# Score tiles in pairs, two tiles ahead into the next group, and one PSUM bank for all turned maxima

**Profiler page.** One profiled execution on the slowest core, in us unless ns is written; L12 is line 12 of the kernel. 1 busy time (PEld: TensorE's weight loads), 2 busy tenths in 40 slices (PEclk: granted clock), 3 DMA queues, 4 the chain that ended last, 5 costly groups with the idle time before them and its releaser, 6 DMA issues.

```text
span 152.5 us, 2388 instructions; the slowest of 8 cores (149.6 to 152.5 us)
## 1 busy us (share of the span) xinstructions
PE 142.3 (93%) x775; PEld 95.1 (62%) x775; DVE 112.2 (74%) x296; ACT 81.5 (53%) x159; POOL 87.6 (57%) x98
## 2 busy tenths in 40 slices
PE   7999899999999999998999999999999999999940
PEld 7879598988769787674433543444466666354730
DVE  0366999278998899989743988498859909598591
ACT  3122889130534344556568774877736397554801
POOL 3300629405053970000599999999999963987430
PEclk9999956999999999999999999999999999999999
DMA  4899999500036998028603880000000000000404
GB/s 77 173 320 321 301 306 317 194 9 0 0 78 144 208 210 193 1 68 203 152 1 111 195 182 6 1 1 0 1 1 6 0 0 0 0 4 0 140 0 138
DMA packets 10050, 15.49 MB, mean 102 GB/s; under 512 B 1333, under 2 KB 3637, under 8 KB 10038
## 3 DMA queue, kind: packets, MB, share of 16 engines
q1 hardware_dynamic: 10038, 15.34, 38.0%
HBM read 7.87 MB, written 1.05 MB: 58 GB/s over the span
## 4 chain that ended last, share of the span: by engine, by line
PE 59%; DMA 9%; DVE 9%; POOL 7%; ACT 7%; SPq 4%; issue 2%; POOLq 1%; DVEq 0%; ACTq 0%
PE s_ps L485 10%; PE av_ps L538 8%; DMA att<-in_xT 8%; PE st_ps L519 6%; PE s_ps L437 4%; PE st_ps L510 4%; POOL probs L1308 3%; PE work_ps L447 3%; PE misc_ps L437 3%; PE st_ps L394 3%; SPq L316 3%; DVE s_ps L1056 3%; PE work_ps L519 2%; PE work_ps L510 2%; PE work_ps L465 2%
## 5 line engine op out<-in xcount | busy, mean ns | idle before, releaser
L1308 POOL TENSOR_TENSOR probs<-probs 128x512 f32<-128x512 f32 x40 | 50.4, 1289 | 22.7 <-PE av_ps L538 21.7
L1056 DVE CUSTOM_DVE_ANT_0 s_ps<-s_ps,mask_q 128x512 f32<-128x512 f32 x64 | 44.1, 702 | 9.0 <-PE s_ps L485 8.9
L870 ACT ACTIVATE probs<-st_ps 128x512 f32<-128x512 f32 x50 | 28.7, 600 | 21.4 <-PE st_ps L519 14.6
L485 PE MATMUL s_ps<-k_stack,q_stack 96*128 96x512 f32 x64 | 26.8, 424 | 0.9 <-DVE row_max L1056 0.7
L519 PE MATMUL st_ps<-q_stack,k_stack 98*128 98x512 f32 x50 | 26.4, 541 | 0.1
L485 PEld LDWEIGHTS s_ps<-k_stack,q_stack 96*128 96x128 f32 x64 | 11.9, 188 | 13.7 <-DVE row_max L1056 8.8
L538 PE MATMUL av_ps<-probs,v 128*32 128x512 f32 x128 | 17.0, 604 | 0.0
L510 PE MATMUL st_ps<-mask_k,ident_bf 128*128 128x512 bf16 x35 | 13.6, 388 | 0.5 <-ACT xs L836 0.3
L519 PEld LDWEIGHTS st_ps<-q_stack,k_stack 98*128 98x128 f32 x50 | 9.7, 196 | 4.0 <-ACT st_ps L856 1.7
L510 PEld LDWEIGHTS st_ps<-mask_k,ident_bf 128*128 128x128 bf16 x35 | 3.4, 97 | 10.8 <-ACT probs L870 7.0
L870 ACT ACTIVATE probs<-work_ps 128x512 f32<-128x512 f32 x14 | 8.5, 606 | 2.4 <-PE work_ps L519 2.4
(11 more groups left out here) (215 smaller groups left out, 312.9 us busy)
## 6 DMA issues: line engine op xcount, KB each, us to landing
q_stack<-q_parts SPq DMA_DIRECT2D x24, 128.0 KB, 2.4
k_stack<-xs SPq DMA_DIRECT2D x24, 128.0 KB, 2.4
probs<-in_adjT SPq DMA_DIRECT2D x2, 1024.0 KB, 12.8
adj_in<-in_adj SPq DMA_DIRECT2D x2, 1024.0 KB, 14.9
att<-in_xT SPq DMA_DIRECT2D x2, 512.0 KB, 8.8
y<-in_x SPq DMA_DIRECT2D x2, 512.0 KB, 15.7
out_x<-out_sb SPq DMA_DIRECT2D x4, 256.0 KB, 2.2
w_in<-in_w SPq DMA_DIRECT2D x1, 256.0 KB, 3.4
```

What stands on the lines that cost most here:

```text
L485: pe.matmul(s_ps[:, tile % 2, :], q_stack[0:96, n, s, qt * P:(qt + 1) * P], k_stack[0:96, n, s, :], start=True, stop=True).then_inc(s_read ...
L870: act.activation(probs[:, buffer_of(n, g, kt), h4, :], st_ps_of(tile), ACT.Exp, scale=SCALE).then_inc(probs_ready, 1)
L1056: dve.tensor_tensor_reduce(s_ps[:, tile % 2, :], s_ps[:, tile % 2, :], mask_q[:, n, i % NT, :], 1.0, 2 * MASKED, ALU.add, ALU.max, row_max ...
L1308: last = pool.tensor_tensor(probs[:, first, h4], probs[:, first, h4], probs[:, other, h4], ALU.add)
```

**Starting point.**

| what | value |
|---|---|
| median of 3 runs | 153.41 us (lowest 153.3) |
| profiled execution, its time | 154.33 us |
| its span on the slowest core | 152.5 us |
| spans of the 8 cores | 149.6 to 152.5 us |
| PE busy | 142.3 us (93%) |
| DVE busy | 112.2 us (74%) |
| ACT busy | 81.5 us (53%) |
| POOL busy | 87.6 us (57%) |

**Task.**

```python
x = _layernorm(x + _L0_gnn_ref(x, L0_gnn_W, L0_gnn_a, adj))
q = (x @ Wq.T).reshape(b, n, NH, DK)      # k and v alike; NH = 8, DK = 32
scores = jnp.einsum('bqhd,bkhd->bhqk', q, k) / jnp.sqrt(jnp.float32(DK))
scores = jnp.where((adj != 0)[:, None, :, :], scores, -jnp.inf)
attn = jax.nn.softmax(scores, axis=-1)
c = jnp.einsum('bhqk,bkhd->bqhd', attn, v).reshape(b, n, h)
gate = jax.nn.sigmoid(jnp.concatenate([c, x], axis=2) @ Wg.T + bg)
x = _layernorm(x + gate * x + (1.0 - gate) * c)
```

**Change tried.** In the groups (0,1) and (1,0) the score tiles of the next group are issued as pairs, with at least about two other pieces of work between two pairs, instead of one before each transposed tile. They run two tiles further ahead: the first two tiles of group (1,0) are issued beside tiles 12 and 13 of group (0,0), and the first two of (1,1) near the end of (0,1). In both groups, and in (0,0), `attend_values` for key tile 2 and the second turn of the maxima now stand ahead of transposed tiles 14 and 15. All turned maxima use `misc_ps`, the bank of the row sums, where half of them used `s_ps` or `av_ps`, and the waits that kept those banks apart are dropped or moved. VectorE and ScalarE take the work in an order to match.

```diff
-        turned_ps = tuple((s_ps[:, 0, 0:P] if part > 1 else av_ps[:, 0:P]) if part % 2 else misc_ps[:, 0:P]
-                          for part in range(PARTS))
+        turned_ps = misc_ps[:, 0:P]
@@ score_tiles
-                    if i == 0:
-                        if GROUPS * n + g > 1:
-                            pe.wait_ge(max_lo_made, 2 * (GROUPS * n + g))
-                        elif tile == 0:
-                            pe.wait_ge(s_j_ready, B)
+                    if tile == 0:
+                        pe.wait_ge(s_j_ready, B)
@@ turn_maxima
-                if part > 1:
-                    pe.wait_ge(max_lo_made, part - 1)
-                if group > 2 and part % 2 == 0:
-                    pe.wait_ge(sums_turned, group - 2)
+                if part:
+                    pe.wait_ge(max_lo_made, part)
+                if group > 1 and part % 2:
+                    pe.wait_ge(sums_turned, group - 1)
@@ group_but_last_values, before
-                score_tiles(*scores, 0, 2)
                 st_tile(n, g, 0)
                 st_tile(n, g, 1)
-                attend_values(*last, NT - 1)
-                for i in range(2, 8):
-                    score_tiles(*scores, i, 1)
-                    st_tile(n, g, i)
-                score_tiles(*scores, 8, 1)
-                attend_values(n, g, 0)
-                for i in range(8, 12):
-                    score_tiles(*scores, i + 1, 1)
-                    st_tile(n, g, i)
-                    if i == 9:
-                        turn_maxima(part)
-                score_tiles(*scores, 13, 1)
-                attend_values(n, g, 1)
-                score_tiles(*scores, 14, 1)
-                for i in range(12, S_TILES):
-                    st_tile(n, g, i)
-                    if n:
-                        gate_x(0, (i - 12) // CT, i % CT)
-                    if i == 12:
-                        score_tiles(*scores, 15, 1)
-                        row_sums(*last)
-                    if i == 13:
-                        turn_maxima(part + 1)
-                attend_values(n, g, NT - 2)
@@ group_but_last_values, after (score_pair(16) is the first pair of the group after the next)
+                score_pair(2)
+                attend_values(*last, NT - 1)
+                st_tile(n, g, 2)
+                score_pair(4)
+                for i in range(3, 7):
+                    st_tile(n, g, i)
+                score_pair(6)
+                st_tile(n, g, 7)
+                attend_values(n, g, 0)
+                score_pair(8)
+                turn_maxima(part)
+                st_tile(n, g, 8)
+                attend_values(n, g, 1)
+                score_pair(10)
+                for i in range(9, 12):
+                    st_tile(n, g, i)
+                score_pair(12)
+                row_sums(*last)
+                st_tile(n, g, 12)
+                if n:
+                    gate_x(0, 0, 0)
+                score_pair(14)
+                st_tile(n, g, 13)
+                if n:
+                    gate_x(0, 0, 1)
+                attend_values(n, g, 2)
+                score_pair(16)
+                turn_maxima(part + 1)
+                for i in range(14, S_TILES):
+                    st_tile(n, g, i)
+                    if n:
+                        gate_x(0, 1, i % CT)
@@ the end of group (0,0) on TensorE
-            for i in range(12, 16):
+            for i in range(12, 14):
                 st_tile(0, 0, i)
-                if i == 13:
-                    turn_maxima(3)
+                score_tiles(1, 0, i - 12, 1)
+            turn_maxima(3)
             attend_values(0, 0, 2)
-            group_but_last_values(0, 1, (1, 0), (0, 0))
-            group_but_last_values(1, 0, (1, 1), (0, 1))
+            for i in range(14, 16):
+                st_tile(0, 0, i)
+            group_but_last_values(0, 1, (0, 0))
+            group_but_last_values(1, 0, (0, 1))
@@ ScalarE
-                exp_tiles(n, g, 4, 5)
+                exp_tiles(n, g, 4, 4)
                 copy_max_hi(part)
-                exp_tiles(n, g, 9, 5)
+                exp_tiles(n, g, 8, 6)
                 copy_max_hi(part + 1)
                 exp_tiles(n, g, 14, 2)
@@ VectorE
             max_tiles(0, 1, 14, 2)
+            max_tiles(1, 0, 0, 2)
             split_maxima(3)
-            max_tiles(1, 0, 0, 14)
+            max_tiles(1, 0, 2, 8)
             split_maxima(4)
+            max_tiles(1, 0, 10, 4)
+            turn_sums(0, 0)
             max_tiles(1, 0, 14, 2)
-            turn_sums(0, 0)
+            max_tiles(1, 1, 0, 2)
             split_maxima(5)
-            max_tiles(1, 1, 0, 2)
             turn_inverted(0, 0)
```

More of the change, by code:

```diff
@@ L490, in turn_maxima @@
                 pe.wait_ge(s_maxed, S_TILES * group + first + PAIR)
-                if part > 1:
-                    pe.wait_ge(max_lo_made, part - 1)
-                if group > 2 and part % 2 == 0:
-                    pe.wait_ge(sums_turned, group - 2)
-                pe.transpose(turned_ps[part][0:PAIR, :], row_max[:, group // GROUPS, group % GROUPS, first:first + PAIR],
+                if part:
+                    pe.wait_ge(max_lo_made, part)
+                if group > 1 and part % 2:
+                    pe.wait_ge(sums_turned, group - 1)
+                pe.transpose(turned_ps[0:PAIR, :], row_max[:, group // GROUPS, group % GROUPS, first:first + PAIR],
                              ident[:]).then_inc(max_turned, 1)
@@ L533, in attend_values @@
                     pe.wait_ge(av_copied, GROUPS * n + g)
-                if u == 0:
-                    pe.wait_ge(max_lo_made, 2)
                 for h4 in range(GH):
@@ L648, in project_v_of, with group_but_last_values, score_pair @@
                 project_v(n, j, between)
-            def group_but_last_values(n, g, scores, last):
-                part = 2 * (GROUPS * scores[0] + scores[1])
-                score_tiles(*scores, 0, 2)
+            def group_but_last_values(n, g, last):
+                part = 2 * (GROUPS * n + g) + 2
+                def score_pair(i):
+                    if GROUPS * n + g + i // S_TILES < GROUPS * B - 1:
+                        score_tiles(*divmod(GROUPS * n + g + 1 + i // S_TILES, GROUPS), i % S_TILES, 2)
@@ L850, in copy_max_hi @@
                     act.wait_ge(max_rows_placed[part - ROWS_KEPT], 2 * LDMA)
-                act.activation(max_hi[:, part % ROWS_KEPT, :], turned_ps[part][0:PAIR, :], ACT.Identity, scale=-1.0
+                act.activation(max_hi[:, part % ROWS_KEPT, :], turned_ps[0:PAIR, :], ACT.Identity, scale=-1.0
                                ).then_inc(max_hi_made, 1)
@@ L1061, in split_maxima @@
                 dve.wait_ge(max_hi_made, part + 1)
-                dve.scalar_tensor_tensor(out=max_lo[:, part % ROWS_KEPT, :], in0=turned_ps[part][0:PAIR, :], scalar=-1.0,
+                dve.scalar_tensor_tensor(out=max_lo[:, part % ROWS_KEPT, :], in0=turned_ps[0:PAIR, :], scalar=-1.0,
                                          in1=max_hi[:, part % ROWS_KEPT, :], op0=ALU.mult, op1=ALU.subtract
@@ L1224, in _ @@
             max_tiles(0, 1, 14, 2)
+            max_tiles(1, 0, 0, 2)
             split_maxima(3)
-            max_tiles(1, 0, 0, 14)
+            max_tiles(1, 0, 2, 8)
             split_maxima(4)
+            max_tiles(1, 0, 10, 4)
+            turn_sums(0, 0)
             max_tiles(1, 0, 14, 2)
-            turn_sums(0, 0)
+            max_tiles(1, 1, 0, 2)
             split_maxima(5)
-            max_tiles(1, 1, 0, 2)
             turn_inverted(0, 0)
-            max_tiles(1, 1, 2, 12)
+            max_tiles(1, 1, 2, 8)
             split_maxima(6)
+            max_tiles(1, 1, 10, 4)
+            turn_sums(0, 1)
             max_tiles(1, 1, 14, 2)
-            turn_sums(0, 1)
             split_maxima(7)
```

**Predicted.** TensorE's own queue was taken as the limit in the two changed groups. Terms of -1.0 (pairs), -0.3 (end of (0,0)) and +0.6 (end of (0,1)) gave about -0.7 us: 152.8 us forecast, range 151.7 to 154.2.

**Outcome.** Run time went up by 1.8%.

| | kernel before | changed kernel |
|---|---|---|
| median of the undisturbed runs | 153.3 us | 156.1 us |
| ratio, 95% interval | | 1.018 [1.0151, 1.021] |
| median span of all cores in the timed runs | 150.2 us (160 spans), on another chip 149.9 us (56 spans) | 153.65 us (24 spans), and 153.65 us again (24, beside the 149.9) |

What follows compares the result with a forecast made beforehand.

Steps and rivals of the forecast that it cites:

- Where it acts: Groups (0,1) and (1,0): TensorE's queue is the limit, busy 16.73 of 16.80 us in (0,1); the change reaches the end.
- the end of (0,0), booked as a gain of 0.3 us: TensorE waited there for ScalarE's mask until 82.18; two score tiles moved there fill idle time, about 0.3 us won.
- The end of (0,1), a new wait of 0.6 us: Tile 1's mask comes 1.3 us after tile 14; TensorE has 0.7 us of work, so waits 0.6 us.
- The end of (1,0): The gate's matmuls cover the new wait that tiles 14 and 15 behind the values bring; no loss was counted.
- The gain from pairs: Groups (0,1) and (1,0): fewer holes before matmuls with late weights, about 0.5 us a group, 1.0 for two.
- The strongest way to end slower: Both group ends: ScalarE's and VectorE's in-order queues wait for the later turn; some 1.5 us lost against 0.5 won, 154.4 us.
- Late rows of maxima: Part of the 154.4 us slower case: the maxima rows reach the transposed tiles late as well; no separate size.

**Why the prediction was wrong.**

**The main cause.** (A group is one graph and four heads; the changed stretch runs through the ends of the groups (0,0), (0,1) and (1,0).) The changed order puts a block of values (1.0 us) ahead of transposed tiles 14 and 15 at the end of group (0,0). ScalarE then stands idle 1.15 us, its exponentials and the two masks that it places for the next group come late, and TensorE waits 0.84 and 0.66 us for them. With only that block put back behind the tiles, the kernel took 1.0032 [0.9996, 1.0067] times the kernel before instead of 1.018, and the median core span (the median of the spans of all cores over the timed runs) fell from 153.65 to 151.3 us, where the kernel before has 150.2.

**Where it acts was right.** The forecast took TensorE's queue as the limit in the changed groups and its delay as reaching the end. Between the first values of (0,0) and the last of (1,0) the changed kernel takes 47.41 us instead of 45.20, on cores at full clock, and from there to the first block of values of (1,1) both take the same 9.1 us.

**The step that failed: the end of (0,0), booked as a gain of 0.3 us.** It was argued that TensorE waits there for ScalarE's mask anyway, so that two score tiles moved there fill idle time. True, but the same end also has the values moved ahead of tiles 14 and 15, and ScalarE, not TensorE, was the limit there: it went without a pause through exponential, mask, exponential and mask. Whatever holds tile 14 back holds that whole row back. The stretch grew by 1.70 us (9.76 to 11.46), of which the two score tiles, 0.24 us each, are work only moved forward: 1.2 us lost instead of 0.3 won. Nor did the 0.3 us appear with the values put back behind the tiles: that stretch took 10.37 us, 0.13 more than before with the two score tiles taken off. The prediction worked this mechanism out for the end of (0,1) and did not apply it to the end of (0,0), where the diff makes the same move and there was less slack.

**The end of (0,1), a new wait of 0.6 us, was right.** The trace has a wait of 0.48 us before that tile. **The end of (1,0) was not free:** the gate's matmuls were said to cover it, and TensorE still waited 0.35 us.

**The gain from pairs did not appear.** 0.5 us a group was forecast from holes before score tiles and mask matmuls. In (0,1) the stretch went from 16.47 to 17.12 us with the same number of tiles; less the wait of 0.48 us it is 16.64 us, still 0.17 more than before. Four transposed tiles in a row now reach ScalarE at once: on core 7 its chain exponential, mask, exponential, copy, two exponentials runs from 82.17 to 85.24 us, and the next values start only then, 0.66 us behind the start of the tile before them, which takes 0.24; in the kernel before they start 0.33 us behind the score tile ahead of them. That this hole took up what the pairs won is argued from these rows; no run changed the pairs alone. In (1,0), with two score tiles fewer (0.48 us), the stretch fell by 0.14 us and holds a wait of 0.35, so about nothing was won there either (0.14 + 0.35 - 0.48).

**Not priced at all: the clock.** In two profiles 6 of 16 cores of the changed kernel fell, right behind the two waits, from a full granted clock to the lower level: 0.51 over 3 us on one of them, which is the 1.2 GHz level in place of 2.4. It cost that core 1.4 us, and the other five 1.4 to 1.6. In the stretch of 4 us that includes the two waits TensorE had been busy 2.51 us. With seven useless matmuls put into the two holes no core fell, the median core span was 152.15 instead of 153.65 us (the mean span 152.0 instead of 153.0), and the time 155.34 instead of 155.93 us, while the masks came as late as ever. None of the 8 cores of the kernel before, nor of the 16 of the two kernels with the block of values put back, had such a drop between 40 and 145 us. Which cores fall stays open: others with the same waits kept the full clock. The page "TensorE: Matmul & The Clock Gate" of the Trainium skill, in its Part 1 on the HAM clock gate, says that the array's default is the throttled rate and that activity is what releases it; the filled holes agree with that.

So the loss of about 3.5 us in the median core span is 2.2 us of longer way between those matmul blocks and the rest clock, some 1.2 to 1.5 us; in the mean over the cores the clock is about 1.0 us, since not every core falls. In the slowest core, which sets the time, the loss shows as 2.8 us. A likely reason, read from one profile: in the kernel before the slowest core, with a span of 152.5 us, had already lost some 2.5 us in its first 40 us, so that the others are 2.1 to 2.9 us under it.

**The other side was named with the wrong size.** The strongest way to end slower had the in-order queues of ScalarE and VectorE waiting at both group ends, 154.4 us. The queue of ScalarE was the right place, but what it waited for at the end of (0,0) was tile 14 and not the turn, whose copy had been made at 75.95 us, before the pause; the clock was missing in it. Late rows of maxima, which it also named, did not occur: no wait on a DMA stands in the changed groups.

**The shared bank is not the cause.** With the bank alone in the kernel before, the time was 1.0015 [0.9962, 1.0068] of it; the trace shows 0.66 us lost to a turn that waits for VectorE to read the sums, a wait that the changed order does not have. And the order alone, in the kernel before with its single score tiles, brought 1.4 us of waits for placed masks and 1.4 us of median core span, 1.0035 [1.0001, 1.0069] in the time.

**What to carry to other kernels.**

When work is reordered on the full engine, look at each place of the diff for an engine behind it that had no pause there: it is the limit at that place, however low its share of the span, and what reaches it later comes back later by as much. Apply a mechanism found at one place of the diff to every place that makes the same move. And look at the granted clock behind every new wait on TensorE: two of 0.84 and 0.66 us close together were followed on some cores by a lower clock that cost as much again, and a cheap test of such a link is to fill the waits with matmuls that nobody reads.

**What the runs showed of the hardware that was not expected.**

- The clock fell behind waits of which the longest was 0.84 us: on one core TensorE was busy 2.51 of 4.00 us, and then had 0.51 of full clock over 3 us. It struck 3 of 8 cores in each of two profiles, with the same program and the same two waits on all eight; a core that kept its clock was busy 2.50 of 4.00 us there. With waits of 0.52, 0.48 and 0.35 us at three ends, none of 8 cores fell, and neither did any of 8 with waits of 0.37 and 0.65 us at one end and 0.36 at another.
- The time of the slowest core hides part of what the median core shows: with the values moved ahead alone, in the kernel before, 1.5 us more way and 1.4 us more median span came out as a ratio of 1.0035.
